# Global attention followed by a windowed transformer: where GpSimd scales the outputs, and where VectorE forms the second silu

## The chip, the cores and the metric

The kernel runs on one core of a Trainium2 chip. The metric is the device time of one execution in microseconds (us); lower is better. Three runs of the kernel before took 1104.87 to 1107.99 us, median 1106.53.

## What is computed

The input is x, 8 sequences of 512 tokens with 128 channels, in float32. The first stage is a global attention with 8 query heads, 2 key/value heads and 32 channels per head, and a gate:

```python
qg = x @ Wq;  q, gate = qg[..., :H*D], qg[..., H*D:]
k = x @ Wk;   v = x @ Wv                       # 2 heads, each serves G = 4 query heads
q, k = partial_rope(q), partial_rope(k)        # the first 8 of 32 channels are rotated
attn = softmax(q @ k.T / sqrt(32))             # every token sees all 512 tokens
out = (attn @ v) * silu(gate)
x = layernorm(x + out @ Wo)
```

The second stage has two layers of windowed attention with a gated feed-forward part and a last layernorm. The change doesn't touch it.

## The kernel before

`global_attention` gives each engine a program of its own, in which the order of the work is written out by hand. `over_batches` calls `head` once, then `batch` for n = 0 to 7, then `drain`. A `batch(n, p, cur, nxt, prev)` works on three sequences at once: the scores of sequence n (`cur`), the projections of n + 1 (`nxt`, false in batch 7), and the last steps of n - 1 (`prev`, false in batch 0). Each engine runs its instructions in order; semaphores tie the engines together (`rden_link`, `split_link`, `dup_ready`, `og_ready` and so on).

- **TensorE** (`tensor`, `batch`). `S(h, t)` (L388) forms the scores of head h and tile t of 128 queries, from which VectorE takes the row maxima. `T(h, t)` (L398) forms them transposed, for the exponentials. `W(g, t)` (L408, L411) weights v and forms the denominators for group g of four heads. `following("qkv", i)` (L367) and `following("gate", g)` (L369) are the projections of the next sequence, `following("turn", i)` and `own("turn", i)` (L376) the transposes of its queries and keys. The first of these, `("turn", H)`, waits for the whole of `split_link`, thus for L753 of VectorE, and for both duplicates of GpSimd. `out_project` (L419) needs both halves of `og`; `turn_result` (L426) turns the normalised result `y`.
- **ScalarE** (`scalar`). The exponentials (L615), the copies out of PSUM, the tanh of the gate (L599), the copies of the weighted sums and the denominators to `outs` and `dens` (L621), and the result to `xs` (L685, L688). `outs_of(1)` waits until GpSimd has read `outs` of group 0 (`og_ready`). TensorE's `own("turn", 3)` at the start of a batch waits for the second copy to `xs`.
- **VectorE** (`vector`). The row maxima `M(h, t)` (L725) run through the batch, with other steps between them: `rotate` (L735 to L738), `high_parts` (L745), `low_parts` (L751, L753), the first `silu` (L760, group 0) after M(5, 2), the reciprocals (L768) and `gates` (L772) of the batch before, `residual` (L779), `statistics` (L784, L787), `normalise` (L792) and the copy to `xtok` (L860). `silu` reads the tanh that ScalarE has left in SBUF, and the gate from PSUM; PSUM's bank is free for the next use only after it.
- **GpSimd** (`gpsimd`). `duplicate_q` (L270) and `duplicate_k` (L275) copy the rounded queries and keys of the next sequence once VectorE's L745 is done. `gated(n - 1, g)` (L282) multiplies the weighted sums by gate over denominator, which gives `og`. `keep_v` (L289) copies v. `deviation` (L295, L298) gives the reciprocal standard deviation for `normalise`.

Two lines of waits matter beside the diff. In `gated`:

```python
pool.wait_ge(rden_link.sem, rden_link.at(n, 3 * g + 3))
pool.wait_ge(outs_ready.sem, outs_ready.at(n, 2 * g + 2))
pool.wait_ge(wo_done.sem, wo_done.past(n, 1))
```

and in `low_parts`, where both operands of each instruction lie in SBUF:

```python
split.add(dve.tensor_tensor(q3[:, :, H:NH, D:2 * D].bitcast(F32R), heads[:, :, H:NH, :],
                            q3[:, :, H:NH, 0:D], ALU.subtract))
```

Of the kernel before, what the change touches and what calls it, by code (L numbers as in the profile page):

```python
# [97 lines left out]
def advance(program, stretches=1):  # L98

    for _ in range(stretches):  # L100
        next(program, None)


def global_attention(nc, io, sems, memory, xtok, xs, ident):
# [10 lines left out]
    def sb(name, shape, dt=F32):  # L115
        return memory.enter_context(nc.sbuf_tensor(name, shape, dt))
# [27 lines left out]
    BANK_OF = {use: HEAD_BANKS[k % 2] for k, use in enumerate(USES)}  # L144
# [24 lines left out]
    gate = [gate0, sb("a_gate1", [P, KV, S])]  # L169
# [38 lines left out]
    def over_batches(engine, head, batch, drain):  # L208

        head(0, 0)  # L210
        batch(0, 0, cur=True, nxt=True, prev=False)
        with engine.Fori(0, (B - 2) // 2) as m:
            for i in range(2):
                batch(m * 2 + (i + 1), 1 - i, cur=True, nxt=True, prev=True)
        batch(B - 1, 1, cur=True, nxt=False, prev=True)
        drain(B - 1, 1)
# [40 lines left out]
    def gpsimd(pool, following_part, early):  # L257
        pool.memset(ones32[:], 1.0).then_inc(consts_set, 1)
        pool.memset(mhalf[:], -0.5).then_inc(consts_set, 1)
        for p in range(2):  # L260

            pool.wait_ge(consts_set, p + 2)
            pool.memset(kT[p][SPLIT:SPLIT + 1, :, :].bitcast(F32), 1.0).then_inc(consts_set, 1)
        pool.wait_ge(consts_set, SETS - 1)
        pool.memset(xs[:], 0.0).then_inc(consts_set, 1)

        def duplicate_q(n):
            pool.wait_ge(split_link.sem, split_link.at(n, 5))
            pool.sem_inc(passed, 1)
            pool.tensor_copy(q3[:, :, 0:H, D:2 * D], q3[:, :, 0:H, 0:D]).then_inc(dup_ready.sem, 1)  # L270

        def duplicate_k(n):
            pool.wait_ge(split_link.sem, split_link.at(n, 5))
            pool.sem_inc(passed, 1)
            pool.tensor_copy(q3[:, :, H:NH, 2 * D:], q3[:, :, H:NH, 0:D]).then_inc(dup_ready.sem, 1)  # L275

        def gated(n, g):
            pool.wait_ge(rden_link.sem, rden_link.at(n, 3 * g + 3))
            pool.wait_ge(outs_ready.sem, outs_ready.at(n, 2 * g + 2))
            pool.sem_inc(passed, 1)  # L280
            pool.wait_ge(wo_done.sem, wo_done.past(n, 1))
            pool.tensor_tensor(og[:, g, :], outs[:], rden[:], ALU.mult).then_inc(og_ready.sem, 1)  # L282

        def keep_v(n, p, g):

            pool.wait_ge(pv_done.sem, pv_done.past(n, (g + 1) * TT))
            pool.wait_ge(head_read.sem, head_read.at(n, PIECE["qkv", TT - 1] + 1))
            pool.sem_inc(passed, 1)
            pool.tensor_copy(v[:, g], qkv[p][:, :, NQK + g * D:NQK + (g + 1) * D]).then_inc(v_ready.sem, 1)  # L289

        def deviation(n):

            pool.wait_ge(norm_link.sem, norm_link.at(n, 1 + 2 * TT))
            pool.sem_inc(passed, 1)
            pool.tensor_scalar(rstd[:, 0, :], mv[:, :, 1], LN_EPS, None, ALU.add).then_inc(rstd_link.sem, 1)  # L295
            pool.wait_ge(rstd_link.sem, rstd_link.at(n, 1))
            pool.sem_inc(passed, 1)
            pool.tensor_tensor(rstd[:, 1, :], rstd[:, 0, :], mhalf[:], ALU.pow).then_inc(rstd_link.sem, 1)  # L298

        def batch(n, p, cur, nxt, prev):  # L300
            if nxt:
                duplicate_q(n + 1)
            if nxt:
                duplicate_k(n + 1)
            if prev:
                gated(n - 1, 0)
            if cur:
                keep_v(n, p, 0)
            if cur:
                keep_v(n, p, 1)  # L310
            if prev:
                gated(n - 1, 1)
            if prev:
                deviation(n - 1)

        def head(n, p):
            duplicate_q(n)
            duplicate_k(n)
            early.prepare(pool)

        def drain(n, p):
            advance(following_part, 3)
            gated(n, 0)
            advance(following_part, 4)
            gated(n, 1)
            advance(following_part)
            deviation(n)
            for _ in following_part:
                pass

        over_batches(pool, head, batch, drain)

    def tensor(pe, following_part):
# [384 lines left out]
    def vector(dve, following_part):  # L718
        dve.wait_ge(consts_in, CONSTS)

        def maxima(n, h, t):
            dve.wait_ge(s_done.sem, s_done.at(n, h * TT + t + 1))
            if t == 0:
                dve.wait_ge(mrow_in.sem, mrow_in.past(n, (h + 1) * TT))
            dve.tensor_reduce(nmax[:, h, t:t + 1], ps[:, S_BANK + t % 2, :], AX_X,  # L725
                              ALU.max, negate=True).then_inc(max_ready.sem, 1)
# [29 lines left out]
        def silu(n, p, g, bank):  # L756

            dve.wait_ge(head_read.sem, head_read.at(n, PIECE["gate", g] + 1))
            dve.wait_ge(rden_link.sem, rden_link.past(n, 3 * g + 3, 2))
            dve.scalar_tensor_tensor(out=gate[p][:, g, :], in0=tanh[:], scalar=1.0,  # L760
                                     in1=ps[:, bank, :], op0=ALU.add, op1=ALU.mult).then_inc(gate_ready.sem, 1)

        def reciprocals(n, chain, g, half, ready=2):
            cols = slice(half * S // 2, (half + 1) * S // 2)
            if half == 0:
                dve.wait_ge(outs_ready.sem, outs_ready.at(n, 2 * g + ready))
                dve.wait_ge(og_ready.sem, og_ready.at(n, g))
            chain.add(dve.reciprocal(rden[:, cols], dens[:, cols]))  # L768

        def gates(n, p, chain, g):  # L770
            chain.settle()
            chain.add(dve.scalar_tensor_tensor(out=rden[:], in0=rden[:], scalar=0.5, in1=gate[p][:, g, :],  # L772
                                               op0=ALU.mult, op1=ALU.mult))
# [22 lines left out]
        def batch(n, p, cur, nxt, prev):  # L796

            split = Chain(dve, split_link, n + 1, passed)
            rden_chain = Chain(dve, rden_link, n - 1, passed)
            norm = Chain(dve, norm_link, n - 1, passed)  # L800

            def M(h, t):
                if cur:
                    maxima(n, h, t)

            M(0, 0)
            M(0, 1)
            M(0, 2)
            M(0, 3)
            M(1, 0)  # L810
            M(1, 1)
            M(1, 2)
            M(1, 3)
            M(2, 0)
            M(2, 1)
            M(2, 2)
            M(2, 3)
            M(3, 0)
            if prev:
                reciprocals(n - 1, rden_chain, 0, 0)  # L820
                reciprocals(n - 1, rden_chain, 0, 1)
                gates(n - 1, 1 - p, rden_chain, 0)
            M(3, 1)
            M(3, 2)
            M(3, 3)
            M(4, 0)
            M(4, 1)
            M(4, 2)
            if nxt:
                rotate(n + 1, 1 - p, split)  # L830
            M(4, 3)
            M(5, 0)
            if nxt:
                high_parts(n + 1, 1 - p, split)
            M(5, 1)
            M(5, 2)
            if nxt:
                low_parts(n + 1, 1 - p, split)
                silu(n + 1, 1 - p, 0, BANK_OF["gate", 0])
            M(5, 3)  # L840
            M(6, 0)
            if prev:
                reciprocals(n - 1, rden_chain, 1, 0)
            M(6, 1)
            M(6, 2)
            if prev:
                reciprocals(n - 1, rden_chain, 1, 1)
                gates(n - 1, 1 - p, rden_chain, 1)
            M(6, 3)
            M(7, 0)  # L850
            M(7, 1)
            if prev:
                residual(n - 1, norm, BANK_OF["projected"])
                statistics(norm)
            M(7, 2)
            if prev:
                normalise(n - 1, norm)
            M(7, 3)
            if prev:
                norm.add(dve.tensor_copy(xtok[:, bass.ds((n - 1) * TT, TT), :], y[:]))  # L860
            if nxt:
                silu(n + 1, 1 - p, 1, BANK_OF["gate", 1])

        def head(n, p):
            split = Chain(dve, split_link, n, passed)
# [975 lines left out]
```

## Time and profile before

| | |
|---|---|
| Median of 3 runs | 1106.53 us (1104.87 to 1107.99) |
| The profiled execution | 1109.77 us, its span 1108.0 us |
| Granted TensorE clock | 0.979 over the span; 1.00 from 70 to 346 us |
| Busy | TensorE 93%, VectorE 80%, ScalarE 68%, GpSimd 49% |
| Distance from one batch to the next | about 46.1 us, batches 1 to 6 |

A row of a timeline has the start in us from the start of the span, the time in us, engine, line, operation, output<-inputs and how many instructions are merged in it; in brackets, the idle time in front and what ended it. A row's time contains the instruction's start-up, so rows of one engine overlap by some 0.1 us. "PE" is TensorE, "DVE" VectorE, "ACT" ScalarE, "POOL" GpSimd.

### The profile page before, as it was taken

The page shows a single profiled execution, that of the slowest core. Times are in us where ns is not written, and L with a number is a line of the kernel's source. Part 1 is how long each engine was busy: PE and PEld are TensorE (multiplying, and loading weights), DVE is VectorE, ACT ScalarE, POOL GpSimd, SP SyncE. Part 2 cuts the span into 40 slices and gives each one's busy share as a digit, 9 for nine tenths or more (in the row PEclk, how much of TensorE's full clock was granted, in tenths as well). Part 3 has the DMA queues.
Part 4 walks back from the last instruction along what each step waited for, and adds up shares of the span by engine and source line. Part 5 has one row for each costly group of instructions (what it writes and reads, how often), then busy time and mean ns, then how long its engine had stood idle before and what let it go on. Part 6 is the DMA issues. An engine that isn't in the chain of part 4 may idle for free.

```text
span 1108.0 us, 28648 instructions
## 1 busy us (share of the span) xinstructions
PE 1028.5 (93%) x8896; PEld 623.3 (56%) x8896; DVE 891.5 (80%) x1608; ACT 751.5 (68%) x1949; POOL 544.6 (49%) x541
## 2 busy tenths in 40 slices
PE   5899999999999888999999988996999999998995
PEld 3545554555544334777767765443677776766442
DVE  2767879778797668999999985657999999996785
ACT  3556666666666537899999984234999999996344
POOL 5102021020111157898988862107888898882231
PEclk8899999999999988999999999998999999999998
DMA  6000000000000010111111111001111111110011
GB/s 184 1 11 2 11 11 0 10 0 10 10 0 1 1 39 20 30 40 31 36 36 30 38 29 41 1 0 49 30 31 39 29 37 35 31 38 12 0 29 48
DMA packets 62066, 28.63 MB, mean 26 GB/s; under 512 B 41098, under 2 KB 52148, under 8 KB 62004
## 3 DMA queue, kind: packets, MB, share of 16 engines
q1 hardware_dynamic: 61572, 27.66, 11.6%
q8 instruction: 33, 0.54, 0.2%
q10 hardware_dynamic: 432, 0.20, 0.1%
q14 instruction: 29, 0.24, 0.1%
HBM read 8.82 MB, written 2.10 MB: 10 GB/s over the span
## 4 chain that ended last, share of the span: by engine, by line
PE 45%; DVE 30%; issue 16%; ACT 4%; DVEq 2%; POOL 2%; DMA 1%; SPq 0%; ACTq 0%; POOLq 0%
DVE b_probs L1624 6%; PE ps_b L1395 6%; PE ps_a L388 5%; PE ps_a L398 5%; DVE b_rc L1584 5%; PE ps_a L408 5%; PE ps_a L411 4%; PE ps_b L1404 4%; PE ps_a L376 3%; DVE b_kT L1610 3%; DVE b_rs L1582 3%; DVE b_ss L1589 2%; PE ps_b L1238 2%; PE ps_a L367 2%; PE ps_a L419 1%
## 5 line engine op out<-in xcount | busy, mean ns | idle before, releaser
L1491 ACT ACTIVATE b_probs<-ps_b,b_bias,b_rn 128x128 f32<-128x128 f32 x512 | 226.4, 464 | 27.2 <-DVE b_bias L1603 27.1
L615 ACT ACTIVATE a_probs<-ps_a 128x512 f32<-128x512 f32 x256 | 147.4, 601 | 100.9 <-PE ps_a L398 99.7
L725 DVE TENSOR_REDUCE a_nmax<-ps_a 128x1 fp32r<-128x512 f32 x256 | 167.9, 684 | 54.7 <-PE ps_a L388 52.0
L1152 POOL TENSOR_TENSOR b_rn<-b_rn,b_mhalf 128x16 f32<-128x16 f32 x64 | 187.6, 2931 | 0.7 <-POOL b_rn L1147 0.7
L1238 PE MATMUL ps_b<-b_wqkv,b_hT 128*128 128x512 f32 x256 | 126.2, 617 | 5.3 <-DVE b_rs L1582 3.2
L1158 POOL TENSOR_TENSOR b_qk<-b_rc,b_rs 128x512 f32<-128x512 f32 x64 | 81.3, 1271 | 83.6 <-DVE b_rs L1582 83.5
L398 PE MATMUL ps_a<-a_qT,a_kT 97*128 97x512 f32 x256 | 117.7, 485 | 3.5 <-ACT a_probs L615 2.7
L388 PE MATMUL ps_a<-a_kT,a_qT 96*128 96x512 f32 x256 | 105.1, 443 | 4.3 <-DVE a_nmax L725 1.9
L270 POOL COPY a_q<-a_q 128x1024 f32<-128x1024 f32 x8 | 8.4, 1055 | 203.3 <-DVE a_q L745 203.3
L1491 ACT ACTIVATION_READ_ACCUMULATOR b_probs<-ps_b,b_bias,b_rn 128x1 f32 x512 | 107.9, 211 | 0.0
L1395 PE MATMUL ps_b<-c_hg,c_w 128*128 128x512 f32 (+1 forms) x192 | 90.4, 595 | 3.1 <-issue 2.1
L1498 ACT COPY b_pT<-ps_b 128x512 f32<-128x512 f32 x128 | 69.2, 590 | 28.5 <-PE ps_b L1312 28.5
L1473 ACT ACTIVATE b_sq<-ps_b 128x1024 f32<-128x1024 f32 x64 | 65.8, 1028 | 29.0 <-PE ps_b L1238 25.6
L1594 DVE TENSOR_REDUCE b_nmax<-ps_b 128x8 f32<-128x1024 f32 x64 | 78.2, 1221 | 8.7 <-PE ps_b L1296 8.5
L1624 DVE TENSOR_TENSOR b_probs<-b_probs,ps_b 128x512 f32<-128x512 f32 x128 | 82.3, 684 | 2.2
L1164 POOL TENSOR_TENSOR b_qk<-b_rc,b_rs 128x512 f32<-128x512 f32 x64 | 81.5, 1273 | 0.0
L1533 ACT ACTIVATE c_gelu<-ps_b,c_cols 128x512 f32<-128x512 f32 (+1 forms) x48 | 32.9, 685 | 71.4 <-PE ps_b L1395 60.0
L1584 DVE TENSOR_TENSOR b_rc<-ps_b,b_tab 128x1024 f32<-128x1024 f32 x64 | 78.3, 1223 | 1.7
L1589 DVE TENSOR_REDUCE b_ss<-b_sq 128x16 f32<-128x1024 f32 x64 | 77.4, 1209 | 0.0
L1312 PE MATMUL ps_b<-ident_sb,b_probs 128*128 128x128 f32 x512 | 70.5, 279 | 4.6 <-DVE b_probs L1624 4.6
L1296 PE MATMUL ps_b<-b_kT,b_qT 64*64 64x128 f32 x2048 | 68.5, 273 | 2.1 <-DVE b_kT L1610 1.8
L398 PEld LDWEIGHTS ps_a<-a_qT,a_kT 97*128 97x128 f32 x256 | 47.8, 192 | 38.8 <-issue 13.8
(123 smaller groups left out, 2242.5 us busy)
## 6 DMA issues: line engine op xcount, KB each, us to landing
b_vmix<-b_v SPq DMA_DIRECT2D x128, 128.0 KB, 2.3
a_qT<-a_nmax SPq DMA_DIRECT2D x256, 0.5 KB, 1.9
a_xstage<-in_x SPq DMA_DIRECT2D x8, 256.0 KB, 2.8
out_x<-xtok SPq DMA_DIRECT2D x8, 256.0 KB, 2.3
b_wqkv<-in_wqkv SPq DMA_DIRECT2D x2, 768.0 KB, 5.4
c_w<-in_w SPq DMA_DIRECT2D x2, 341.0 KB
b_xpos<-in_xpos SPq DMA_DIRECT2D x1, 512.0 KB, 7.1
b_wo<-in_lwo SPq DMA_DIRECT2D x2, 256.0 KB, 5.5
```

The source lines that it names most:

```text
L388: pe.matmul(ps[:, S_BANK + t % 2, :], qT[0:SPLIT, h, t * P:(t + 1) * P], kT[p][0:SPLIT, h // G, :], start=True, stop=True).then_inc(s_done ...
L398: pe.matmul(ps[:, ST_BANK + i % NST, :], kT[p][0:SPLIT + 1, h // G, t * P:(t + 1) * P], qT[0:SPLIT + 1, h, :], start=True, stop=True).then ...
L615: act.activation(probs[:, h // G, h % G, t, :], ps[:, ST_BANK + i % NST, :], ACT.Exp, scale=SM_SCALE).then_inc(exp_ready.sem, 1)
L725: dve.tensor_reduce(nmax[:, h, t:t + 1], ps[:, S_BANK + t % 2, :], AX_X, ALU.max, negate=True).then_inc(max_ready.sem, 1)
L1152: pool.tensor_tensor(rn[:, t, :], rn[:, t, :], mhalf[:], ALU.pow).then_inc(rn_link.sem, 1)
L1164: pool.tensor_tensor(qk[:, p, 1, :], rc[:, p, 1, :], rs[:, p, 1, :], ALU.add).then_inc(k_link.sem, 1)
L1238: last = pe.matmul(ps[:, QK_BANK + j, :], hT[:, t, :], wqkv[:, j * INNER:(j + 1) * INNER], start=True, stop=True)
L1395: pe.matmul(ps[0:m, up_bank(n, i, a), :], w1[:, a * HID + i * P:a * HID + i * P + m], hg[:, n % 2], start=True, stop=True).then_inc(up_don ...
L1491: act.activation(probs[:, t % 2, e, :], ps[:, S_BANK + r, a * P:(a + 1) * P], ACT.Exp, scale=rn[:, t, h:h + 1], bias=bias[:, t % 2, e:e + ...
L1584: dve.tensor_tensor(c, x, cos, ALU.mult).then_inc(rot_ready.sem, 1)
L1589: dve.tensor_reduce(ss[:, t, :], sq[:, t % 2, :].rearrange("p (h d) -> p h d", d=LD), AX_X, ALU.add).then_inc(ss_ready.sem, 1)
L1624: dve.tensor_tensor(x, x, rden[:, heads, :].to_broadcast([P, PAIRS, P]), ALU.mult).then_inc(p_ready[r].sem, 1)
```

## The change

Two steps change their place in two hand-written orders. On GpSimd, `gated(n - 1, 0)` moves from behind the two duplicates to the head of the batch. On VectorE, the `silu` of the next sequence's gate group 1 moves from the end of the batch to in front of `normalise`, behind M(7, 2). No instruction is added or removed. In batch 0 there is no `prev`, so only the silu moves; in batch 7 there is no `nxt`, so neither order changes. `head` and `drain` stay as they are.

```diff
@@ gpsimd, batch
+            if prev:
+                gated(n - 1, 0)
             if nxt:
                 duplicate_q(n + 1)
             if nxt:
                 duplicate_k(n + 1)
-            if prev:
-                gated(n - 1, 0)
             if cur:
                 keep_v(n, p, 0)
@@ vector, batch
             M(7, 2)
+            if nxt:
+                silu(n + 1, 1 - p, 1, BANK_OF["gate", 1])
             if prev:
                 normalise(n - 1, norm)
             M(7, 3)
             if prev:
                 norm.add(dve.tensor_copy(xtok[:, bass.ds((n - 1) * TT, TT), :], y[:]))
-            if nxt:
-                silu(n + 1, 1 - p, 1, BANK_OF["gate", 1])
```

## Rows read from the trace of the kernel before

**Rows 1.** The page, busy time of the engines over the span.

```profile
PE 1028.5 (93%) x8896; PEld 623.3 (56%) x8896; DVE 891.5 (80%) x1608; ACT 751.5 (68%) x1949; POOL 544.6 (49%) x541
```

**Rows 2.** The table of waits, 30 to 520 us: total us, times, longest us.

```profile
PE ps_a L376 <- ACT xs L688: 7.0, 6, 1.2
...
PE ps_a L376 <- DVE a_q L753: 6.6, 7, 1.4
...
ACT a_outs L621 <- POOL a_og L282: 6.6, 6, 1.1
```

**Rows 3.** The chain of waits; then TensorE's and ScalarE's timeline, 184 to 188 us.

```profile
185.05 1.24 DVE a_q L751
186.29 1.24 DVE a_q L753
...
184.85 1.04 PE L411 MATMUL ps_a<-a_probs,a_ones 128*32 128x512 f32 x8
...
186.40 0.40 PE L398 MATMUL ps_a<-a_qT,a_kT 97*128 97x512 f32 x1
187.65 0.64 PE L376 MATMUL ps_a<-ident_sb,a_q 128*96 128x128 f32 x4 [0.85 <-DVE a_q L753]
188.04 0.47 PE L398 MATMUL ps_a<-a_qT,a_kT 97*128 97x512 f32 x1
...
186.52 1.09 ACT L615 ACTIVATE a_probs<-ps_a 128x512 f32<-128x512 f32 x2
```

**Rows 4.** GpSimd's timeline, 183 to 188 us.

```profile
183.39 1.04 POOL L270 COPY a_q<-a_q 128x1024 f32<-128x1024 f32 x1 [26.06 <-DVE a_q L745]
184.37 0.40 POOL L275 COPY a_q<-a_q 128x256 f32<-128x256 f32 x1
184.74 1.27 POOL L282 TENSOR_TENSOR a_og<-a_outs,a_rden 128x512 f32<-128x512 f32 x1
185.95 1.72 POOL L289 COPY a_v<-a_qkv 128x128 f32<-128x128 f32 x2
```

**Rows 5.** VectorE's timeline, 183 to 188 us.

```profile
183.84 1.29 DVE L725 TENSOR_REDUCE a_nmax<-ps_a 128x1 fp32r<-128x512 f32 x2 [0.61 <-PE ps_a L388]
185.05 1.24 DVE L751 TENSOR_TENSOR a_q<-a_qkv,a_q 128x256 fp32r<-128x256 f32 x1
186.21 1.30 DVE L753 TENSOR_TENSOR a_q<-a_qkv,a_q 128x1024 fp32r<-128x1024 f32 x1
```

**Rows 6.** Batch 0 on VectorE and GpSimd; last, a group of the page (mean ns).

```profile
47.47 0.41 DVE L751 TENSOR_TENSOR a_q<-a_qkv,a_q 128x256 fp32r<-128x256 f32 x1
47.80 1.41 DVE L753 TENSOR_TENSOR a_q<-a_qkv,a_q 128x1024 fp32r<-128x1024 f32 x1
...
48.09 1.52 POOL L289 COPY a_v<-a_qkv 128x128 f32<-128x128 f32 x2
...
L1584 DVE TENSOR_TENSOR b_rc<-ps_b,b_tab 128x1024 f32<-128x1024 f32 x64 | 78.3, 1223 | 1.7
```

**Rows 7.** Line 289: ns at least, in the median, at most.

```profile
L289 POOL COPY a_v<-a_qkv x16: 282/487/1289, 48.1 to 368.7; 128x128 f32<-128x128 f32 x16
```

**Rows 8.** VectorE's timeline, 173 to 178 us.

```profile
173.94 0.69 DVE L772 SCALAR_TENSOR_TENSOR a_rden<-a_rden,a_gate 128x512 f32<-128x512 f32 x1
174.55 2.66 DVE L725 TENSOR_REDUCE a_nmax<-ps_a 128x1 fp32r<-128x512 f32 x4
```

**Rows 9.** Timelines of VectorE, ScalarE and TensorE, 201 to 207 us.

```profile
201.71 0.66 DVE L725 TENSOR_REDUCE a_nmax<-ps_a 128x1 fp32r<-128x512 f32 x1
203.55 1.12 DVE L792 TENSOR_SCALAR a_y<-a_y,a_mv,a_rstd 128x128 f32<-128x128 f32 x4 [1.18 <-POOL a_rstd L298]
...
205.84 0.68 DVE L760 SCALAR_TENSOR_TENSOR a_gate<-a_tanh,ps_a 128x512 f32<-128x512 f32 x1
...
201.04 0.59 ACT L599 ACTIVATE a_tanh<-ps_a 128x512 f32<-128x512 f32 x1
...
205.20 0.66 PE L426 MATMUL ps_a<-ident_sb,a_y 128*128 128x128 f32 x4
```

## The prediction

> **What bounds the kernel now.** I read the page first. TensorE is busy for 93% of the span [rows 1], so a change on another engine pays only where TensorE is seen waiting for that engine. The change lies in the global attention, so the next view is the table of waits over 30 to 520 us, searched for TensorE rows [rows 2]. Inside the batch loop two waits recur: the transposes (L376) wait for `a_q` of L753, 7 times, 6.6 us in all, and they wait for the copy to `xs` (L688), 6 times, 7.0 us in all. The third row there is the output copy on ScalarE (L621), held by GpSimd's `a_og`, 6 times, 6.6 us in all.
>
> The chain of waits in the batch at 162 to 208 us shows the first wait from inside [rows 3]. The chain leaves TensorE, goes through VectorE's L751 (1.24 us) and L753 (1.24 us), and comes back to TensorE's transposes of 187.65. TensorE's own timeline has 0.85 us of idle in front of them; the matmul before had started at 186.40 [rows 3]. The same wait stands in the batches of 95, 141, 187, 234, 280 and 326 us with 0.83 to 0.88 us each, and in batch 0 with 1.4 us, where no earlier batch is being finished; these are the seven [rows 2].
>
> Why is L751 so long? It subtracts only 256 elements per partition. The two timelines side by side answer: GpSimd runs the two duplicates, then `a_og` (L282) from 184.74 to 186.01 and then the two copies of `v` [rows 4]. VectorE starts L751 at 185.05 and ends it at 186.29, which is 0.28 us after `a_og` ends [rows 5]. In batch 0, where there is no `a_og` at this place, the same L751 takes 0.41 us, and L753 starts 0.33 us after it instead of 1.16 us [rows 6]. Both L751 and `a_og` read two tiles of SBUF. So L751 stands still until `a_og` is done. The copies show the same thing the other way round: one takes 282 ns at best and 1,289 ns at worst [rows 7], the long one being that which runs into L753.
>
> The Trainium skill, page SBUF — State Buffer, section "Who interferes with whom", says that a VectorE instruction with two SBUF inputs and a GpSimd instruction that reads SBUF exclude each other, and that the one that starts first holds its share for the whole instruction. By that rule the late one waits; by mere sharing of bandwidth it would run slower all the way. An end that comes 0.28 us after the end of `a_og` speaks for the first.
>
> **Part one: the scaling moves to the head of GpSimd's batch.** Today `gated(n-1, 0)` stands behind both duplicates, which wait for L745; GpSimd is idle for 26.06 us before them [rows 4]. What `gated` itself waits for is there much earlier. The gate product L772 ends at 174.63 [rows 8], and the copies to `outs` and the projection of the batch before are older still. So `a_og` would run from about 174.7 to 176.0, 7 us before the duplicates at 183.39 can start: they are not delayed. Beside it VectorE runs four maxima, which read PSUM [rows 8]; no contention is priced there. Nothing is added and no DMA moves. Each of batches 1 to 6 gains as follows; batch 0 has no `prev`, batch 7 has no duplicates and no L751.
> - L751 to L753: 1.16 us [rows 5] becomes 0.33 us [rows 6]. Gain 0.83.
> - L753: 1.30 us today. The nearest row of a tensor_tensor with 1024 elements and one operand from PSUM has 1.22 us [rows 6]. Gain 0.08 at most, nothing at least.
> - L753 therefore ends 0.83 to 0.91 us earlier, at 186.60 to 186.68 instead of 187.51. TensorE follows 0.14 us later, as now, at 186.74 to 186.82. Its preceding matmul ends at 186.80. So the idle of 0.85 goes almost exactly. I take 0.85.
> - The first copy of `v` moves up to 184.74. With its shortest duration of 282 ns [rows 7] it ends at about 185.03; L751 cannot start before VectorE's two maxima end at 185.13 [rows 5]. Cost nothing. This is close: slipping, it would cost up to 0.28 us. The second copy waits for TensorE's weighted sums (L411, from 184.85 for 1.04 us [rows 3]), done at 185.9, when L753 is already running (from 185.4); it will be the one that waits. Nobody needs it before the next group is weighted. Cost nothing; 0.28 us if it should get in first.
> - ScalarE no longer waits 1.1 us before L621. That is not on the path. The exponential behind it starts at 186.52 today [rows 3] and ends by 187.12; the matmul that overwrites its bank stands behind the transposes and starts at 188.04 [rows 3], in future near 187.2. So even without the earlier start it would just be met, and with it there is room. Gain nothing.
>
> What is late next behind the transposes? From 187.65 to 201.69 TensorE has no other gap of over 0.2 us in the timeline, so the gain isn't taken back by a wait of its own. The next real one is the wait for `xs` at the batch's end. It follows ScalarE's copies, which start when TensorE's last weighted sums end, so it moves earlier as a whole and keeps its 1.2 us.
>
> **Part two: silu in front of the normalise step.** Today silu (0.68 us) is last in VectorE's batch, at 205.84. In future it follows M(7,2), which ends at 202.37, and needs the tanh of ScalarE, done at 201.63 [rows 9]. It runs from 202.3 to 203.0. The normalise step waits for GpSimd's `rstd` anyway and starts at 203.55, with 1.18 us of idle before it [rows 9]. So silu fits with 0.5 us to spare, and if this cover were gone there is a second one: `y` is complete at 204.67, TensorE turns it only at 205.20 [rows 9]. At the other end VectorE gets free 0.6 us earlier, but the next maxima wait for TensorE, and TensorE for `xs` of L688. Net nothing; at best 0.1 us a batch. In batch 0 silu pushes M(7,3) back by 0.6 us, and TensorE needs that maximum only 2 us later: nothing.
>
> **Sum.** 6 x 0.85 = 5.1 us. The profiled execution took 1109.77 us and would take 1104.7. The median of the runs, 1106.53, lies 3.2 us lower; the saving is the same there: **1101.4 us**, 0.46% faster. About 0.3%, 3.3 us, is what a measurement of this kernel can tell from no change.
>
> **Rivals.**
> - A, the forecast: `a_og` was what held L751, six times. 1101.4 us, chance 0.76, with 1099.8 to 1103 as its own range (0.91 a batch and 0.1 from silu give 6.1 us; 0.6 a batch gives 3.6; the runs of before spread over 3 us).
> - B, the copies of `v` take the place of `a_og`. They read SBUF too and now arrive right when L751 starts. For it: the gap between the end of the first copy and L751 is only 0.1 us. Against: in both places where I can see the order, the instruction that started first ran through. If both copies get in front, 0.56 us a batch are lost, 0.29 remain, 1.7 us in all: 1104.8 us. Chance 0.13. The rule of the page named above gives this result if the first copy is still running at 185.13, and A if it isn't.
> - C, the gain is real at 187 us and is lost again, because another row of waits that now shows no gap becomes the limit (the row maxima's transfers, or the reciprocals on VectorE). 1106.5 us. Against: all those are released by the same work, which moves with it. Chance 0.07.
> - D, slower: silu waits for tanh and holds the normalise step, and so the turn of the result, the copies to `xs` and the first transposes of the next batch. Silu hurts only once it ends after 204.05 (203.52 plus the 0.53 us of the second cover), thus when tanh ends after 203.3, 1.7 us later than today; to outweigh 5.1 us and 3.3 us more, it has to be 3.1 us late. Then the time is about 1110 us. Nothing delays tanh: ScalarE gets more room. Chance 0.04.
>
> **How the numbers follow.** The time is A's. The range goes from 1099.5 (A's best) to 1105.0, which takes in B; C and D and some tails are left out. Faster by over 0.3% means below 1103.2: most of A, 0.72. Within 0.3%: B, C and A's weak end, 0.23. Slower: D and chance, 0.05.
>
> **What would show it.** Right: L751 at about 0.41 us in all of batches 1 to 6, `a_og` of the first half at 10 us before the duplicates, TensorE's wait for L753 down from 0.85 to under 0.1 us in each, ScalarE's wait for `a_og` gone, the distance from batch to batch down from 46.1 to 45.2 us, and silu inside the idle before L792, which keeps its start relative to `rstd`. Wrong: L751 still above 0.6 us with a copy of `v` beside it (B), a new TensorE wait between 187 us and the batch's end (C), or TensorE waiting for `a_y` (D).

## The result, and the profile after

The changed kernel took 1100.32 us in the median of ten runs (1097.64 to 1102.27), the kernel before 1105.07 us beside it (1103.2 to 1107.99). The ratio is 0.9957 with a 95% interval of 0.9946 to 0.9968, so 3.5 to 6.0 us were saved, about 4.8. The forecast saving was 5.1. The forecast time was 1101.4 us, 1.1 above the measured one: the kernel before took 1105.07 us in these runs and not the 1106.53 that the forecast started from, which is 1.5 us, and the saving was some 0.4 us smaller. In a later comparison the same pair gave 0.9947 (0.9931 to 0.9963).

The total is a blunt tool for 5 us. The traces are sharper: the duplicate of the queries (L270) marks the same place in every batch, and from the first to the last of six such marks there are five distances. These rows are the first and the last mark of before, then of after, from GpSimd's timelines:

```profile
91.20 1.04 POOL L270 COPY a_q<-a_q 128x1024 f32<-128x1024 f32 x1 [41.60 <-DVE a_q L745]
...
321.65 1.04 POOL L270 COPY a_q<-a_q 128x1024 f32<-128x1024 f32 x1 [25.96 <-DVE a_q L745]
```

```profile
90.75 1.04 POOL L270 COPY a_q<-a_q 128x1024 f32<-128x1024 f32 x1 [7.13 <-DVE a_q L745]
...
316.96 1.04 POOL L270 COPY a_q<-a_q 128x1024 f32<-128x1024 f32 x1 [7.22 <-DVE a_q L745]
```

That is 46.09 us a batch before and 45.24 us after, 0.85 us less, as forecast.

GpSimd's timeline of the changed kernel, 172 to 185 us, answers to [rows 4]:

```profile
172.81 1.28 POOL L282 TENSOR_TENSOR a_og<-a_outs,a_rden 128x512 f32<-128x512 f32 x1 [17.62 <-DVE a_rden L772]
181.25 1.04 POOL L270 COPY a_q<-a_q 128x1024 f32<-128x1024 f32 x1 [7.16 <-DVE a_q L745]
182.22 0.40 POOL L275 COPY a_q<-a_q 128x256 f32<-128x256 f32 x1
182.57 0.29 POOL L289 COPY a_v<-a_qkv 128x128 f32<-128x128 f32 x1
183.97 0.63 POOL L289 COPY a_v<-a_qkv 128x128 f32<-128x128 f32 x1 [1.11 <-PE ps_a L411]
```

The scaling now stands alone, 7 us ahead of the duplicates. The first copy of v ends at 182.86. VectorE's timeline shows what that leaves for L751, to be read beside [rows 5] and, further down, [rows 9]:

```profile
181.70 1.29 DVE L725 TENSOR_REDUCE a_nmax<-ps_a 128x1 fp32r<-128x512 f32 x2 [0.62 <-PE ps_a L388]
182.90 0.41 DVE L751 TENSOR_TENSOR a_q<-a_qkv,a_q 128x256 fp32r<-128x256 f32 x1
183.24 1.22 DVE L753 TENSOR_TENSOR a_q<-a_qkv,a_q 128x1024 fp32r<-128x1024 f32 x1
...
199.30 0.67 DVE L760 SCALAR_TENSOR_TENSOR a_gate<-a_tanh,ps_a 128x512 f32<-128x512 f32 x1
200.56 1.12 DVE L792 TENSOR_SCALAR a_y<-a_y,a_mv,a_rstd 128x128 f32<-128x128 f32 x4 [0.59 <-POOL a_rstd L298]
```

L751 takes 0.41 us instead of 1.24, L753 1.22 instead of 1.30 and starts 0.34 us after it. The moved silu fills half of the idle in front of L792: 0.59 us are left of 1.18. TensorE's timeline at the same place shows no idle in front of the transposes, where [rows 3] had 0.85 us:

```profile
184.26 0.40 PE L398 MATMUL ps_a<-a_qT,a_kT 97*128 97x512 f32 x1
184.59 0.64 PE L376 MATMUL ps_a<-ident_sb,a_q 128*96 128x128 f32 x4
```

The table of waits, 30 to 520 us, sums it up, beside [rows 2]:

```profile
ACT a_outs L621 <- PE ps_a L411: 30.2, 15, 3.0
...
PE ps_a L376 <- ACT xs L688: 7.0, 6, 1.2
...
PE ps_a L376 <- DVE a_q L753: 1.6, 1, 1.6
```

TensorE waits for L753 once, in batch 0, instead of seven times. Its wait for `xs` is what it was. One row is not as forecast: ScalarE's waits before L621 for GpSimd are gone, but the waits for TensorE at the same line went from 9 to 15. It waits as long as before, 1.09 us in this batch, for something else:

```profile
183.89 0.59 ACT L621 COPY a_outs<-ps_a 128x512 f32<-128x512 f32 x1 [1.09 <-PE ps_a L411]
```

### The profile page after: what moved, and what is told of

Read it like the earlier page. It is cut to its first block, busy times and chain, and to the rows that moved or that the text cites. A ratio compares the mean times of both kernels' runs of the same rounds, so it can differ in the third digit from the quotient of the medians.

```text
span 1098.8 us, 28648 instructions
## 1 busy us (share of the span) xinstructions
PE 1026.1 (93%) x8896; PEld 622.8 (57%) x8896; DVE 886.7 (81%) x1608; ACT 751.2 (68%) x1949; POOL 540.0 (49%) x541
## 4 chain that ended last, share of the span: by engine, by line
PE 47%; DVE 28%; issue 16%; ACT 4%; DVEq 2%; POOL 2%; DMA 1%; SPq 0%; ACTq 0%; POOLq 0%
DVE b_probs L1624 6%; PE ps_b L1395 6%; PE ps_a L398 6%; PE ps_a L408 6%; PE ps_a L388 5%; PE ps_a L411 5%; DVE b_rc L1584 5%; PE ps_b L1404 4%; PE ps_a L376 3%; DVE b_kT L1610 3%; DVE b_rs L1582 3%; DVE b_ss L1589 2%; PE ps_b L1238 2%; PE ps_a L367 2%; PE ps_a L419 1%
## 5 line engine op out<-in xcount | busy, mean ns | idle before, releaser
L282 POOL TENSOR_TENSOR a_og<-a_outs,a_rden 128x512 f32<-128x512 f32 x16 | 20.5, 1280 | 194.7 <-DVE a_rden L772 194.7
L1171 POOL TENSOR_TENSOR b_qk<-b_qk,b_rn 128x512 f32<-128x512 f32 x64 | 66.7, 1043 | 5.0
```

## The experiments

Each was run beside the kernel before on the same chip, in three groups of four; ratios of one group compare directly. The groups are the scaling alone, the silu alone, the scaling one place back and the in-place scaling; then `xs` first, the three silus, these with the maxima, and v twice; then v three times, `xs` on both engines, and the changed kernel and `xs` first once more. "Distance" is the mean from batch to batch, from the five distances between batches 1 and 6.

### The scaling alone

```diff
+            if prev:
+                gated(n - 1, 0)
             if nxt:
                 duplicate_q(n + 1)
             if nxt:
                 duplicate_k(n + 1)
-            if prev:
-                gated(n - 1, 0)
```

> Only GpSimd's scaling moves to the head of its batch; silu stays last. Theory (the two-operand subtraction L751 stood still until the scaling let go): the whole gain, 4.5 to 5.2 us below the kernel before, L751 at 0.42 us in batches 1 to 6, TensorE's wait for L753 gone there. Rival (the silu move carries part of it, by freeing the gate's bank or VectorE at the turn of the batch): 1 us or more less gain than with both.

Ratio 0.9964 (0.9951 to 0.9977), 4.0 us; distance 45.23 us, L751 at 0.416 us. The whole gain in the loop is there without the silu. The total falls a little short of the expected 4.5, within its interval.

### The silu alone

```diff
             M(7, 2)
+            if nxt:
+                silu(n + 1, 1 - p, 1, BANK_OF["gate", 1])
             if prev:
                 normalise(n - 1, norm)
...
-            if nxt:
-                silu(n + 1, 1 - p, 1, BANK_OF["gate", 1])
```

> Only silu moves in front of the normalise step; the scaling stays behind the duplicates. Theory: no change, within 0.6 us of the kernel before; the idle in front of L792 falls from 1.18 to 0.6 us and the first transposes of a batch keep their wait of 1.2 us for xs. Rival (silu's move carries part of the gain): 1 us or more faster. Rival D: slower by up to 4 us, with TensorE waiting for a_y.

Ratio 1.0003 (0.9994 to 1.0013); distance 46.10 us. Nothing gained and nothing lost. VectorE's timeline shows the silu in the idle:

```profile
201.40 0.68 DVE L760 SCALAR_TENSOR_TENSOR a_gate<-a_tanh,ps_a 128x512 f32<-128x512 f32 x1
202.67 1.12 DVE L792 TENSOR_SCALAR a_y<-a_y,a_mv,a_rstd 128x128 f32<-128x128 f32 x4 [0.59 <-POOL a_rstd L298]
```

### The scaling one place further back

If the scaling holds L751, then a later scaling must hold it longer. In the kernel before, it goes behind the first copy of v:

```diff
-            if prev:
-                gated(n - 1, 0)
             if cur:
                 keep_v(n, p, 0)
+            if prev:
+                gated(n - 1, 0)
```

> Kernel before, with the scaling moved one place further back, behind the first copy of v. Theory of the held port: the scaling starts and ends 0.28 us later, so L751 ends 0.28 us later, and so do TensorE's transposes: 1.2 to 2.2 us slower than before, L751 at about 1.5 us. Rival (L751 is slow in the loop for a reason other than the scaling, as a semaphore or the duplicates): L751 stays at 1.24 us and the time stays within 0.5 us.

GpSimd's and VectorE's timelines:

```profile
182.71 1.27 POOL L282 TENSOR_TENSOR a_og<-a_outs,a_rden 128x512 f32<-128x512 f32 x1
```

```profile
182.78 1.48 DVE L751 TENSOR_TENSOR a_q<-a_qkv,a_q 128x256 fp32r<-128x256 f32 x1
184.19 1.31 DVE L753 TENSOR_TENSOR a_q<-a_qkv,a_q 128x1024 fp32r<-128x1024 f32 x1
```

L751 ends at 184.26, 0.28 us after the scaling's end at 183.98, exactly the gap that [rows 4] and [rows 5] gave. It takes 1.48 us, 0.24 more, and the distance is 46.33 us, 0.24 more. Over six batches that is 1.4 us, as expected. The total, 1.0006 (0.9994 to 1.0017), can't resolve it. The start of L751 lies 0.07 us after that of the scaling: the one that started first ran through, in 1.27 us, which is what the scaling takes in the changed kernel with no such subtraction beside it (1.28).

### ScalarE let go, the scaling not moved

The scaling at the head of the batch also frees `outs` for ScalarE earlier. This kernel takes away that wait by itself. ScalarE writes the weighted sums into `og`, GpSimd scales them in place, and the order on GpSimd is that of before:

```diff
-            pool.tensor_tensor(og[:, g, :], outs[:], rden[:], ALU.mult).then_inc(og_ready.sem, 1)
+            pool.tensor_tensor(og[:, g, :], og[:, g, :], rden[:], ALU.mult).then_inc(og_ready.sem, 1)
...
             act.wait_ge(pv_done.sem, pv_done.at(n, (g + 1) * TT))
-            act.wait_ge(og_ready.sem, og_ready.at(n, g))
+            act.wait_ge(rden_link.sem, rden_link.at(n, 3 * g))
+            act.wait_ge(wo_done.sem, wo_done.past(n, 1))
...
-                    keep(n - back, g, outs, O_BANK)
+                    keep(n - back, g, og[:, g, :], O_BANK)
```

> Kernel before, with the scaling at its old place, but ScalarE writes the weighted sums straight into og and GpSimd scales them in place, so that ScalarE need not wait for the scaling before it overwrites outs. Theory: ScalarE's wait of 1.1 us was never on the path; L751 stays at 1.24 us, TensorE's wait for L753 stays at 0.85 us, and the time stays within 0.6 us of the kernel before. Rival (the gain of the change came through ScalarE being let go earlier): 2 to 5 us faster with L751 still at 1.24 us.

Ratio 1.0002 (0.9988 to 1.0016); distance 46.17 us, L751 at 1.24 us. Taking this wait away gains nothing. TensorE's and ScalarE's timelines also say why ScalarE doesn't start earlier at all:

```profile
181.80 1.04 PE L410 MATMUL ps_a<-a_probs,a_ones 128*32 128x512 f32 x8
...
183.04 0.59 ACT L621 COPY a_og<-ps_a 128x512 f32<-128x512 f32 x1 [1.14 <-PE ps_a L410]
```

`W` signals the weighted sums only together with the denominators, whose last matmul (here L410) ends at 182.84. In the kernel before, both things that L621 waits for came within 0.12 us: this signal at 185.89 [rows 3], the scaling at 186.01 [rows 4]. The table named the later one, and taking it away uncovers the other. So this kernel doesn't show what an earlier ScalarE would be worth. But ScalarE waits 1.09 us in the changed kernel too, so the gain can't have come by that way either.

### More work ahead of the normalise step

Two kernels measure the cover of part two. The first puts two more silus of 448 columns in front of the moved one, the second also puts the last maxima there:

```diff
+            for j in range(2 if repeat else 0):
+                dve.scalar_tensor_tensor(out=scratch[:, j, :], in0=tanh[:, 0:448], scalar=1.0,
+                                         in1=ps[:, bank, 0:448], op0=ALU.add, op1=ALU.mult)
...
+            M(7, 3)
             if prev:
                 normalise(n - 1, norm)
-            M(7, 3)
```

(the last hunk in the second kernel only; `repeat` is true for the moved silu in batches 1 to 6, and the tile `scratch` is read by nobody).

> Changed kernel, with two further silus of 448 columns (into an unused tile) in front of the moved one, about 1.1 us more of VectorE ahead of the normalise step in batches 1 to 6. Theory of the two covers (0.6 us of idle before L792, then 0.55 us until TensorE turns y): L792 starts 0.5 to 0.6 us later, TensorE is reached just in time; within 0.8 us of the changed kernel. Rival D (whatever stands in front of the normalise step is paid): 3 to 6.6 us slower than the changed kernel.

> As with the three silus, and the last maxima M(7,3) also in front of the normalise step: about 1.7 us of VectorE more in front of it than in the changed kernel. Theory: both covers are used up, 1.15 us of the 1.7 to 1.8 us are hidden and about 0.6 us a batch are paid, through turn of y, xs and the first transposes: 3 to 4.5 us slower than the changed kernel, TensorE's matmul L426 waiting for a_y. Rival (further slack downstream on ScalarE): under 1 us.

The first: 0.9938 (0.9921 to 0.9955) against the kernel before, distance 45.24 us, as in the changed kernel. In VectorE's and TensorE's timelines the normalise step (here L796) starts directly behind the silu and is done at 201.87; TensorE turns y (here L427) at 202.04, without a wait:

```profile
200.76 1.11 DVE L796 TENSOR_SCALAR a_y<-a_y,a_mv,a_rstd 128x128 f32<-128x128 f32 x4
...
202.04 0.66 PE L427 MATMUL ps_a<-ident_sb,a_y 128*128 128x128 f32 x4
```

All 1.1 us are hidden, and 0.17 us of cover are left.

The second: 0.9992 (0.9975 to 1.0008), 5.4 permille above the first, 6 us. VectorE's timeline, then TensorE's:

```profile
201.25 0.69 DVE L726 TENSOR_REDUCE a_nmax<-ps_a 128x1 fp32r<-128x512 f32 x1
201.85 1.11 DVE L796 TENSOR_SCALAR a_y<-a_y,a_mv,a_rstd 128x128 f32<-128x128 f32 x4
```

```profile
201.56 1.04 PE L412 MATMUL ps_a<-a_probs,a_ones 128*32 128x512 f32 x8
203.01 0.66 PE L427 MATMUL ps_a<-ident_sb,a_y 128*128 128x128 f32 x4 [0.42 <-DVE a_y L796]
```

Now TensorE waits for y, and the mechanism of rival D exists. It needs some 1.2 us more in front of the normalise step before it costs anything.

The mean distance is 45.96 us, 0.72 more than with three silus, but this mean hides two things. The five distances are 45.70, 45.73, 45.72, 46.94 and 45.70 us. Four of them grew by some 0.47, which fits the 0.42 us that TensorE waits. In the batch of 46.94 us, TensorE was busy for only 0.85 of the 2 us from 249.25, and then its granted clock was 0.50 from 251.25 to 253.25 us and 0.65 in the next 2 us; that batch took 1.2 us more than its neighbours. So the maxima cost about 0.47 us a batch, 2.9 us over six. With the 1.2 us of the one batch and 1.8 us between the loop and the second stage (23.88 against 22.08 us, between the marks that the section on `xs` explains), this makes 5.9 of the 6.2 us between the two traces.

### More copies of v in front of L751

Rival B said that the copies of v would take the scaling's place. The first copy is done twice, in another kernel three times (the additional ones into an unused tile):

```diff
+            for j in range(2 if g == 0 else 0):
+                pool.tensor_copy(scratch[:, j], qkv[p][:, :, NQK + g * D:NQK + (g + 1) * D])
             pool.tensor_copy(v[:, g], qkv[p][:, :, NQK + g * D:NQK + (g + 1) * D]).then_inc(v_ready.sem, 1)
```

> Changed kernel, with the first copy of v done twice on GpSimd (the additional one into an unused tile, in front). The last copy then still runs when L751 wants to start. Theory of the held port (who starts first runs through, the other waits): L751 waits 0.15 to 0.25 us, to about 0.6 us, and the transposes of TensorE start that much later: 0.9 to 1.5 us slower than the changed kernel. Rival (only an instruction with two operands on GpSimd holds L751, a plain copy doesn't): L751 stays at 0.42 us, no change.

> Changed kernel, with two additional copies of v in front of the first (into an unused tile), so that three copies of 0.24 us stand where L751 wants to start. In the run with one additional copy L751 grew only by 0.06 us and no time was lost. Theory (an exclusive hold, who starts first): L751 waits for the end of the copy that is running, 0.05 to 0.15 us, and the last copy then waits for L751; or, if GpSimd keeps the port between its copies, L751 takes about 0.75 us and the transposes start 0.3 us later, 1.8 us in all. Rival (a plain copy doesn't hold L751): L751 at 0.42 us.

Done twice: ratio 0.9943 (0.9924 to 0.9962), distance 45.24 us. L751 grew by 0.06 us only, and TensorE didn't notice. The size that I expected was wrong: the copy ended at 182.94, VectorE was ready for L751 at 182.83, so a tenth was all that could be lost. Done three times, GpSimd's and VectorE's timelines:

```profile
181.27 0.53 POOL L291 COPY a_scratch<-a_qkv 128x128 f32<-128x128 f32 x2
181.74 0.48 POOL L292 COPY a_v<-a_qkv 128x128 f32<-128x128 f32 x1
```

```profile
181.60 0.47 DVE L754 TENSOR_TENSOR a_q<-a_qkv,a_q 128x256 fp32r<-128x256 f32 x1
181.99 1.31 DVE L756 TENSOR_TENSOR a_q<-a_qkv,a_q 128x1024 fp32r<-128x1024 f32 x1
```

The third copy takes 0.48 us instead of 0.29: read from these durations, L751 got in between the second and the third, so GpSimd doesn't keep VectorE out between two of its instructions. The copy then got in ahead of the large subtraction, which takes 1.31 us, the 0.08 us more that it also had in the kernel before. Two copies beside the two subtractions cost 0.06 and 0.09 us, not 0.28 each. The distance is 45.30 us.

### The next wait: xs

With L753 out of the way, the largest wait of TensorE in a batch is that for `xs`, here in the changed kernel:

```profile
204.77 0.64 PE L376 MATMUL ps_a<-ident_sb,a_q 128*96 128x128 f32 x4 [1.19 <-ACT xs L688]
```

One kernel puts the second copy to `xs` in front of the copy of the denominators (run twice); another gives it to VectorE, which is idle there:

```diff
@@ first kernel, scalar, batch
-            dens_of(0, back=0)
             if prev:
                 act.copy(xs[0:64, n - 1, 0:S], ps[0:64, BANK_OF["normed"], :]).then_inc(xs_ready.sem, 1)
+            dens_of(0, back=0)
@@ second kernel, scalar, batch
-            if prev:
+            if prev and not nxt:
                 act.copy(xs[0:64, n - 1, 0:S], ps[0:64, BANK_OF["normed"], :]).then_inc(xs_ready.sem, 1)
@@ second kernel, vector, batch, behind the copy to xtok
+                if nxt:
+                    dve.wait_ge(xn_turned.sem, xn_turned.at(n - 1, 1))
+                    dve.tensor_copy(xs[0:64, n - 1, 0:S], ps[0:64, BANK_OF["normed"], :]).then_inc(xs_ready.sem, 1)
```

> Changed kernel, with ScalarE's second copy to xs in front of the copy of the denominators at the end of the batch. Theory: the next real wait of TensorE is the one for xs, 1.15 to 1.19 us in six batches; it starts 0.48 us earlier, so 6 x 0.48 = 2.9 us below the changed kernel, if nothing behind the denominators is late. Rival (the exponential and the maxima behind it then bound the start of the batch): less than 1 us, with a new wait in the first 5 us of the batch.

> The kernel with the second copy to xs in front of the copy of the denominators once more, beside the changed kernel on the same chip. Its distance from batch to batch was 44.75 us, 0.49 us less than the changed kernel's, which makes 2.9 us over six batches; expected 2 to 3.5 us below the changed kernel, if the rest of the program doesn't give it back.

> Changed kernel, with VectorE making one of the two copies to xs (in batches 1 to 6) while ScalarE makes the other. Theory: TensorE's wait for xs at the start of a batch ends some 1.0 to 1.1 us earlier than in the changed kernel (it then follows one copy behind the turn of y, not three); the distance from batch to batch falls from 45.24 to about 44.3 us, 5 to 6 us less in all. Rival: VectorE's maxima at the start of the batch are late by the 0.6 us of the copy and TensorE waits for them: 44.7 us or more.

> The changed kernel once more, for comparison on the same chip with the three others of this call: 45.24 us from batch to batch, 4 to 5.5 us below the kernel before.

The first kernel's distance is 44.75 us in both runs, 0.49 less than the changed kernel's, as expected. Yet its total is not shorter: 0.9936 (0.9917 to 0.9954) in the one group, 0.9946 (0.9932 to 0.9960) in the other, where the changed kernel has 0.9947. Most of the gain of the loop is missing in the totals. These are the stretches of 403 to 430 and 700 to 780 us, in the table of busy time by stretch (the last number but two is the granted TensorE clock), for the changed kernel and then for the first kernel, both of the last group:

```profile
403.00:430.00 27.00, 20.88 (x188) 13.18 (x181) 24.02 (x42) 15.50 (x51) 18.23 (x18) 0.87 0.10 22
...
700.00:780.00 80.00, 71.38 (x397) 35.55 (x397) 56.94 (x106) 38.61 (x94) 38.69 (x38) 0.98 0.08 21
```

```profile
403.00:430.00 27.00, 20.54 (x169) 13.74 (x170) 22.10 (x40) 15.68 (x51) 17.11 (x16) 0.81 0.07 16
...
700.00:780.00 80.00, 70.15 (x367) 34.68 (x366) 54.41 (x101) 36.47 (x86) 36.81 (x37) 0.96 0.08 21
```

These stretches are cut at fixed times, at which the kernels have come to different points of their work. Between equal marks the comparison is cleaner. The marks are the start of the last scaling (L282), the start of the first copy to `xs` behind it (L697, or the same line moved), and the end of the span; "clock" is TensorE's granted clock between the first two. Each row is one trace:

| Kernel | Last scaling | To the copy to `xs` | Clock | From there to the end |
|---|---|---|---|---|
| before | 412.81 | 22.30 | 0.85 | 672.9 |
| changed | 406.42 | 22.00 | 0.84 | 670.4 |
| changed, once more | 405.46 | 21.97 | 0.84 | 670.4 |
| in-place scaling | 409.91 | 21.92 | 0.84 | 669.9 |
| `xs` first | 403.02 | 23.92 | 0.79 | 672.7 |
| `xs` first, once more | 403.13 | 23.90 | 0.79 | 672.6 |
| `xs` on both engines | 398.88 | 23.87 | 0.79 | 670.0 |
| three silus and the maxima | 409.92 | 23.88 | 0.79 | 672.7 |
| three copies of v | 405.45 | 23.91 | 0.79 | 672.6 |

The five traces that aren't in the table have 22.08 to 22.31 us at 0.85.

In the last group, the first kernel is 2.3 us ahead of the changed kernel at the last scaling and loses 1.9 of them up to the copy to `xs`; its other trace takes as long there. It loses another 2.3 us between the first GELU behind 700 us and the first behind 1000 us (310.30 against 312.63). This second loss doesn't belong to the kernel with `xs` first: the kernel before has it too (672.9), and the profiled runs of `xs` first were the slowest of their six both times (1101.37 and 1101.41 us, against medians of 1100.06 and 1100.28). How much a typical run loses there is not shown. The kernel with three copies of v is level with the changed kernel at the last scaling and late by 1.94 us at the copy to `xs`; with the second loss this is why its total, 0.9977, is 3 permille above the changed kernel's although its loop costs only 0.06 us more a batch.

The second kernel is the best: 1095.63 us, ratio 0.9907 (0.9894 to 0.9921), against 0.9947 of the changed kernel in that group, some 4.4 us below it and 10 below the kernel before. Its distance is 44.33 us, 0.91 less than the changed kernel's and close to the 44.3 expected. It pays for the slower way to the copy to `xs` like the first kernel, but its trace doesn't have the second loss. TensorE's wait at the start of the batch is down from 1.19 us to 0.19:

```profile
199.65 0.68 DVE L865 COPY xs<-ps_a 64x512 f32 x1
```

```profile
200.39 0.64 PE L376 MATMUL ps_a<-ident_sb,a_q 128*96 128x128 f32 x4 [0.19 <-DVE xs L865]
```

## Why the forecast held, and where it didn't

- **L751 was held by the scaling.** Shown from both sides: scaling earlier, 0.42 us; scaling later, 1.48 us. Both in the kernel before and with the later scaling, L751 ends 0.28 us behind the scaling's end. The term of 0.83 us for the start of L753 came out as 0.82 (1.16 to 0.34), that of 0.08 us for L753 itself as 0.08. The prediction took this second term from a row of another instruction and gave no cause; the kernel with three copies of v suggests one, the copy of v that gets in ahead of L753.
- **TensorE takes it one for one.** 0.85 us a batch forecast, 0.85 measured in the distance, 5.1 us over six batches; the totals gave 4.8 (3.5 to 6.0). Nothing was lost behind the loop in the traces: from the last scaling to the copy to `xs` they show 22.30 us at a clock of 0.85 before and 22.00 us at 0.84 after. The two profiled executions are 9 us apart (spans of 1108.0 and 1098.8 us), more than the change is worth: that of before took 1109.77 us, longer than any of the ten runs beside the changed kernel.
- **The silu is worth nothing.** Shown by itself. The two covers were put at 0.5 and 0.53 us; about 1.1 us more of VectorE fitted with 0.17 us to spare, so both are there, and another 0.6 us of VectorE costs about 0.47 us a batch.
- **A step that missed:** "ScalarE no longer waits 1.1 us before L621". It waits 1.09 us still, for TensorE's signal of the weighted sums, which came 0.12 us before the scaling's end in the kernel before. It cost the forecast nothing, since ScalarE's start was never part of the gain.
- **Rival B's price was too high.** 0.56 us a batch were put down for two copies getting in front; 0.06 and 0.09 us were seen with three copies, since GpSimd lets VectorE in between two of its instructions and the copy is short. The rival could never have reached 1104.8 us by that way.
- **Rival C** didn't come about for this change, but it did for the next one: the kernel with `xs` first gained 2.9 us in the loop, and its trace lost 1.9 of them right behind it, not through one of the waits that the prediction named.
- **Two figures of the working don't agree with its own terms.** Rival A's best case, 6.1 us below 1106.53, is 1100.4 us; it stands there as 1099.8 and later as 1099.5, with the spread of the runs as the only reason. And the scaling was to stand "at 10 us before the duplicates", while 174.7 and 183.39 are 8.7 us apart; it was 8.4. Neither bears on the forecast time.

## What to carry to other kernels

When a VectorE instruction with both inputs in SBUF takes longer than a twin elsewhere, look at what GpSimd runs beside it: an order that costs GpSimd nothing can free an engine three steps further on. Before counting on a wait that goes, look up the end of everything else that the waiting instruction needs, not only of the releaser that the table names. And read a change of a fraction of a percent from the distance between two equal marks in the trace, look at each distance before taking the mean, and compare other stages between equal marks too, not between equal times. Then check the totals for what is given back elsewhere.

## What the runs showed of the hardware

The scaling held the subtraction until its own end: L751 took 1.24 and 1.48 us instead of 0.41, and the scaling took 1.27 us with and 1.28 us without it. The Trainium skill, page SBUF — State Buffer, section "Who interferes with whom", states such an exclusive hold, in which the one that starts first goes through its whole instruction and the other waits. The traces here agree, with an end 0.28 us behind the scaling's end in two kernels. The hold ends with each instruction: by the durations of 0.47 and 0.48 us, VectorE got in between two copies of GpSimd that stood directly behind each other.

TensorE's granted clock behind the loop was in no forecast. The table of busy time by stretch shows it in steps of 2 us, for the changed kernel (the run beside it) and then for the kernel with `xs` first; the first number with a count is TensorE's busy time, the last but two the granted clock:

```profile
417.00:419.00 2.00, 0.00 (x0) 0.00 (x0) 2.00 (x3) 0.00 (x0) 1.92 (x2) 1.00 0.01 4
419.00:421.00 2.00, 0.63 (x4) 0.42 (x4) 2.00 (x4) 1.80 (x9) 0.17 (x2) 1.00 0.00 0
421.00:423.00 2.00, 1.96 (x3) 0.87 (x4) 1.71 (x3) 2.00 (x10) 2.00 (x2) 0.66 0.00 0
423.00:425.00 2.00, 2.00 (x18) 0.68 (x19) 1.41 (x3) 1.54 (x3) 2.00 (x4) 0.50 0.00 0
```

```profile
415.00:417.00 2.00, 0.37 (x4) 0.13 (x2) 2.00 (x3) 0.00 (x0) 1.92 (x2) 1.00 0.01 4
417.00:419.00 2.00, 0.63 (x4) 0.42 (x4) 2.00 (x3) 1.35 (x7) 0.59 (x1) 0.86 0.00 0
419.00:421.00 2.00, 1.51 (x2) 0.84 (x3) 2.00 (x3) 2.00 (x10) 1.58 (x2) 0.50 0.00 0
421.00:423.00 2.00, 2.00 (x3) 0.34 (x1) 1.56 (x4) 1.23 (x4) 2.00 (x4) 0.50 0.00 0
423.00:425.00 2.00, 2.00 (x33) 1.64 (x36) 0.00 (x0) 1.02 (x1) 2.00 (x1) 0.50 0.00 0
```

In the changed kernel TensorE has little work from 417 to 421 us, and runs at 0.66 and 0.50 from 421 to 425 us. With `xs` first it has little work from 415 to 419 us and stands at 0.50, thus at 1.2 GHz, in all three steps from 419 to 425 us. The longer way to the copy to `xs` always comes with the lower clock: all 14 traces have either 21.92 to 22.31 us at 0.84 or 0.85, or 23.87 to 23.92 us at 0.79. The time of arrival doesn't decide between the two. The in-place kernel and that with three silus and the maxima arrive at 409.91 and 409.92 us and take 21.92 and 23.88 us; the changed kernel, run once more, and that with three copies of v arrive at 405.46 and 405.45 us and take 21.97 and 23.91 us. What does decide is not settled by these runs. They do show that some 2 us of a gain in one stage can be missing in the next, beside a lower clock.
